# Last attention of an eight-block network: both units' products with values moved together, and a third buffer for the turned exponentials

## The diff under test

The products with values of a sequence's first unit no longer stand behind the second unit's turn. They stand in the first unit of the next sequence, behind its scores and directly ahead of the second unit's products. Only the last sequence keeps the old place. The turned exponentials have three buffers in place of two, and the copy into one waits for the values three units back.

```diff
-        expT = sb3("expT", [P, 2, 8, P])
+        expT = sb3("expT", [P, 3, 8, P])
...
-                                             expT[:, u % 2, i, :], start=True, stop=True)
+                                             expT[:, u % 3, i, :], start=True, stop=True)
                     m.then_inc(summed, 1)
...
                     if h == 0:
                         if u > 0:
+                            values(u - 2)
                             values(u - 1)
                         if b + 2 < NB:
                             turn_x(b + 2)
...
                         turn(u)
                         if u == UNITS - 1:
                             turn_rows(0)
-                        values(u - 1)
+                            values(u - 1)
...
-                    need(act, summed, u - 1)
-                    nc.scalar.copy(expT[:, u % 2, :, :], K.T[:, :, :].rearrange("p a (h k) -> p (a h) k", k=P)).then_inc(turned_copied, 1)
+                    need(act, summed, u - 2)
+                    nc.scalar.copy(expT[:, u % 3, :, :], K.T[:, :, :].rearrange("p a (h k) -> p (a h) k", k=P)).then_inc(turned_copied, 1)
```

## The program it belongs to

```python
def _L3_xattn_ref(memory, query, b, seq_len):
    UNITS, NUM_HEADS, MASK_VALUE = 128, 16, -1000000000000.0
    k_mem, v_mem = jnp.split(memory, 2, axis=2)          # memory: (32, 128, 256)
    Q = _split_heads(query, NUM_HEADS) * dh ** (-0.5)    # query: layernorm(x), (32, 128, 128)
    Kh = _split_heads(k_mem, NUM_HEADS)
    Vh = _split_heads(v_mem, NUM_HEADS)
    logits = jnp.einsum('bhqd,bhkd->bhqk', Q, Kh) + b
    valid = (jnp.arange(S)[None, :] < seq_len[:, 0:1]).astype(jnp.float32)
    logits = logits + MASK_VALUE * (1.0 - valid)[:, None, None, :]
    weights = jax.nn.softmax(logits, axis=-1)
    out = jnp.einsum('bhqk,bhkd->bhqd', weights, Vh)
    return out.transpose(0, 2, 1, 3).reshape(B, S, UNITS)
...
x = x + jnp.tanh(g_xattn[3]) * _L3_xattn_ref(ctx_2048, _layernorm(x, axis=-1), L3_xattn_b, itok_Bx1_68_817)
x = x + jnp.tanh(g_ffn[3]) * _L3_ffn_ref(...)
```

## Where the time went without the edit

| | before |
|---|---|
| median of three runs | 1422.09 us |
| the profiled execution's own time | 1423.95 us |
| its span in the trace | 1422.1 us |
| granted TensorE clock, mean | 0.964 |
| busy, share of the span | PE 93%, PEld 70%, DVE 76%, ACT 49%, POOL 46% |
| busy in 1250 to 1300 us, of 50.00 us | PE 50.00, PEld 30.88, DVE 44.53, ACT 39.83, POOL 38.47 |
| granted clock from 1110, 1160, 1200 us on | 0.66, 0.83, 1.00 |

### Its profile

How to read it: one execution, slowest core, us unless ns; L and a number is a source line. 1 busy time by engine, 2 the same in 40 slices (tenths; PEclk the granted TensorE clock), 3 DMA queues, 4 the chain that set the end, 5 groups by cost and what they waited for, 6 DMA issues and landing times. The chain is left out here.

```text
span 1422.1 us, 28838 instructions
## 1 busy us (share of the span) xinstructions
PE 1329.3 (93%) x11035; PEld 996.0 (70%) x11043; DVE 1076.6 (76%) x2381; ACT 694.9 (49%) x1094; POOL 650.0 (46%) x838
## 2 busy tenths in 40 slices
PE   6999979999899889999999999999975689999998
PEld 4677747777666578888888878888864545666666
DVE  5888756877788658888888888887655669888832
ACT  3666634445433134444444444444432537888843
POOL 3555527443355514444444444444341046878631
PEclk9999979999999999999999999999997669999999
DMA  7252114231222300000000011110000000000001
GB/s 222 86 169 72 49 59 131 111 120 61 62 62 69 83 22 23 24 23 24 23 24 24 23 38 38 47 33 9 1 1 8 3 11 13 12 14 13 7 23 37
DMA packets 57498, 66.51 MB, mean 47 GB/s; under 512 B 8538, under 2 KB 44228, under 8 KB 56980
## 3 DMA queue, kind: packets, MB, share of 16 engines
q1 hardware_dynamic: 56096, 64.15, 15.0%
q10 hardware_dynamic: 1268, 0.53, 0.2%
HBM read 62.09 MB, written 2.49 MB: 45 GB/s over the span
## 5 line engine op out<-in xcount | busy, mean ns | idle before, releaser
L2288 POOL TENSOR_TENSOR l_exp<-l_exp,l_rec 128x1024 f32<-128x1024 f32 x64 | 121.4, 1897 | 315.4 <-DVE l_rec L2107 315.4
L1967 PE MATMUL J<-ctxT,w_wkv 128*128 128x128 f32 x1024 | 126.3, 283 | 2.7 <-DVE l_gbias L2083 2.7
L1967 PEld LDWEIGHTS J<-ctxT,w_wkv 128*128 128x128 f32 x1024 | 120.2, 196 | 6.7 <-issue 3.0
L1980 PE MATMUL J<-w_wkv,ctxT 128*128 128x512 f32 x256 | 120.7, 594 | 0.0
L2105 DVE TENSOR_REDUCE l_rec<-l_exp 128x8 f32<-128x1032 f32 x64 | 78.6, 1228 | 47.6 <-ACT l_exp L2235 47.6
L2091 DVE TENSOR_REDUCE l_top<-S 128x8 f32<-128x1024 f32 x64 | 78.0, 1219 | 27.8 <-PE S L2007 27.3
L2230 ACT COPY l_qT<-J 128x512 f32<-128x512 f32 x64 | 37.5, 586 | 114.2 <-PE J L1995 114.2
L2221 ACT ACTIVATE l_kT<-J,l_neg_nullk 128x512 f32<-128x512 f32 x64 | 43.5, 680 | 88.1 <-PE J L1967 88.0
L3171 ACT ACTIVATE l_exp<-l_exp 128x1024 f32<-128x1024 f32 x64 | 67.7, 1058 | 38.1 <-DVE l_exp L3036 38.1
L2027 PEld LDWEIGHTS O<-l_expT,l_vals 128*64 128x64 f32 x1024 | 54.9, 137 | 33.5 <-ACT l_expT L2239 29.8
L2235 ACT ACTIVATE l_exp<-l_exp 128x1032 f32<-128x1032 f32 x64 | 68.2, 1065 | 20.4 <-DVE l_exp L2097 19.1
(11 more groups left out here) (483 smaller groups left out, 3488.9 us busy)
## 6 DMA issues: line engine op xcount, KB each, us to landing
m_spread<-m_kept SPq DMA_DIRECT2D x32, 512.0 KB, 5.5
ctxT<-in_ctxT SPq DMA_DIRECT2D x64, 128.0 KB, 3.7
m_spread<-m_kept SPq DMA_DIRECT2D x32, 256.0 KB, 4.8
l_fold_w<-in_up_w SPq DMA_DIRECT2D x9, 512.0 KB, 4.0
l_fold_w<-in_down_w SPq DMA_DIRECT2D x9, 512.0 KB, 3.8
ctx<-in_ctx SPq DMA_DIRECT2D x8, 512.0 KB, 5.1
w_wkv<-in_L_xattn_Wkv SPq DMA_DIRECT2D x1, 2048.0 KB, 8.2
l_kT<-in_ctxT SPq DMA_DIRECT2D x64, 32.0 KB
```

The costliest lines, as they stand in the source:

```text
L1967: m = nc.tensor.matmul(K.J[:, i, t * P:(t + 1) * P], K.w["wkv2"][:, j, f:f + P], ctxT[:, b % 4, j, :], start=(j == 0), stop=(j == 1))
L1980: m = nc.tensor.matmul(K.J[:, 0, :], ctxT[:, b % 4, j, :], K.w["wkv2"][:, j, f:f + 512], start=(j == 0), stop=(j == 1))
L2288: nc.gpsimd.tensor_tensor(exp[:, s, :, 0:P], exp[:, s, :, 0:P], bc(rec[:, s, :].unsqueeze(2), [P, NT, P]), ALU.mult)\
```

## Timing with the edit

Change in run time: -0.27%.

| | before | after |
|---|---|---|
| median of 22 runs | 1422.54 us (1418.49 to 1426.29) | 1418.95 us (1413.19 to 1420.96) |
| ratio to before, 95% interval | | 0.9973 (0.9964 to 0.9982) |
| the profiled execution's own time | 1423.95 us | 1416.0 us |
| its span in the trace | 1422.1 us | 1414.2 us |
| busy in 1250 to 1300 us: DVE, ACT, POOL | 44.53, 39.83, 38.47 | 44.95, 40.95, 41.12 |

The change saves 3.6 us. The two profiled executions lie 7.9 us apart, which is more than the change gives: the first turning of x in the last attention starts at 1152.4 us before and at 1148.2 us after, though the kernels are the same up to there. From that turning to the end they take 269.7 us before and 266.0 us after, so 3.7 us less.

A forecast was written before the change was run, and what follows sets the result against it. TensorE was taken to bound the steady part of the last attention. Saving 0.07 to 0.14 us in each of 31 sequences, 2.2 to 4.4 us, a little more at low clock, gave 1418.9 us, range 1416.3 to 1421.6 us.

The forecast's parts named there:

- TensorE sets the pace of the steady part: Last attention, 1225 to 1290 us: the chain of waits is TensorE's groups alone, so other engines matter only if TensorE waits.
- the saving is one change of tile shape per sequence: TensorE's order in each sequence: one values-to-scores border falls away, with a drain of 0.14 us before the next tile shape.
- The border inside the pair: Between the two adjacent groups of values of the same shape: a border remains, estimated at 0 to 0.07 us.
- Each of 31 sequences saves it: Last attention: 0.07 to 0.14 us saved in each of 31 sequences, so 2.2 to 4.4 us.
- The scores cover the copy that the values used to cover: Second unit's turned exponentials: scores run to 1256.63 us, first values to about 1257.06, while the copy ends at 1256.68.
- The third buffer keeps ScalarE's copy from waiting: Turned exponentials: a third buffer spares ScalarE's copy a wait for the values that now come later; no size given.
- A little more where the clock is still low: Sequences run while the clock is still low: a saving a little above the 2.2 to 4.4 us; no size given.
- VectorE follows: VectorE waits 0.65 us per sequence for the turn, so it can follow a period shorter by 0.1 us.
- The rival: ScalarE's queue slips, TensorE waits 0.15 us per sequence for a copied buffer: 1424.5 us; slower by over 0.2%: 0.08.

## Afterwards

### Why the prediction was right, and which step in it was not

**TensorE sets the pace of the steady part, and the saving is one change of tile shape per sequence: right, and shown.** In the new order TensorE works the two groups of products with values of a sequence ("values" below, sixteen matmuls each) directly one after the other. So a change from values to scores falls away once per sequence. This is the main cause of the measured gain: in the steady part a sequence takes 5.83 us in place of 5.97. The prediction took the length of a group of values, 0.57 us, against 0.43 us in which its sixteen matmuls can go four abreast, and put the other 0.14 us down to the drain, in which the last matmuls run out before another tile shape can start. Its reading of the 0.43 us was loose: between 1255.80 and 1256.00 us the slices show 12 matmuls in flight throughout, which says little of how fast four join, and 4 x 0.11 is 0.44. The two groups together confirm it, since they take 0.44 us more than one alone (1.01 against 0.57 us). Counting in the chain of waits the groups that follow one of another shape (transposes use the array as 128x128, scores 33 rows, values 32 columns), the new order has 5 such borders per sequence, the old one 6, and the kernel with x turned between the two groups of values 7. They take 5.83, 5.97 and 6.12 us per sequence: one border costs 0.14 to 0.15 us, with the same matmuls in all three. In whole time the kernel with 7 measured 1427.59 us where before took 1421.59, ratio 1.0042 (1.0029 to 1.0055).

The Trainium skill, TensorEngine Tiling (Array Packing), section Key Properties, states that changing the tiling mode, and not just the tile, drains TensorE. The traces agree: a change between shapes costs 0.14 to 0.15 us here, and between two groups of values of the same shape nothing is seen.

**The border inside the pair, estimated at 0 to 0.07 us: it is about 0.** Two groups of values together take 1.01 us, which is 2 x 0.43 + 0.15. So the saving per sequence was 0.137 us, the upper end of the predicted 0.07 to 0.14, and 31 x 0.137 = 4.2 us. The predicted 1418.9 us lies 3.2 us below the 1422.09 us that it started from, and the measured gain was 3.6 us (1422.54 to 1418.95). That they lie so close is partly luck: the prediction took a smaller saving per sequence, and did not foresee that some of the 4.2 us would be missing in the whole.

**Each of 31 sequences saves it: this term was too large, by three sequences.** The prediction read TensorE's pace from 1225 to 1290 us and used it for all. But over some 22 us near the start of the attention, from about when the clock has risen, the chain of waits runs mostly through VectorE and TensorE stands waiting, so a shorter path through TensorE gives nothing: between the same two groups of transposes there, 3.5 sequences apart, both kernels take 23.7 us, though the new one passes three changes of shape less. The other 28 sequences make 28 x 0.137 = 3.8 us. In the two profiled executions, which had nearly the same time at half clock in this attention (21.4 and 21.6 us), it took 3.7 us less from its first turning of x to the end of the kernel.

**The scores cover the copy that the values used to cover: right, and it matters.** The copy of a sequence's second unit of turned exponentials ends 0.06 us after the first group of values starts, and the second group comes 0.37 us after that. With the pair put directly ahead of the scores instead, the borders are as few but TensorE stands 0.74 us per sequence for the copy, and the kernel took 1439.13 us, ratio 1.0125 (1.0109 to 1.0141).

**The third buffer keeps ScalarE's copy from waiting: this step was wrong.** The new kernel has three buffers for the turned exponentials in place of two. The third frees nothing. When a sequence's first unit is copied, both groups of values of the sequence before stand ahead of the turn that this copy waits for, so its buffer is already read; only two turned units are ever open. The new order with two buffers has the same 5.83 us per sequence. It first took 1420.29 us, ratio 1.000 (0.999 to 1.001), but run beside the new kernel on one chip it took 1419.57 us, the new kernel 1419.68. The old order with three buffers kept its 5.97 us, and took 1420.18 us, ratio 0.9991 (0.9980 to 1.0002). So the gain per sequence comes from the order alone; in whole time the runs leave room for some tenths of a microsecond from the buffer, at most about one.

**A little more where the clock is still low: right, and too small to count.** At half clock (the lower of TensorE's two levels, 1.2 GHz) a group of values takes 1.01 us, and the two together 1.86 us, so a sequence saves 0.16 us in place of 0.137. Only one sequence of the profiled executions falls there.

**In whole time the gain is smaller than the 3.8 us, and for this the cause is in part open.** It was 3.6 us in the first comparison (22 runs each), and only 1.4 us in a second one (1421.12 to 1419.68 us, ratio 0.9990, 0.9976 to 1.0003), where it isn't clear of the noise. By the second alone the change would be under 0.2%, which the prediction gave a chance of 0.36. One thing that differs from run to run is how long TensorE is granted half its clock around the start of this attention: within the 30 us from 1145 us, the mean granted clock was 0.60 in a profiled execution of the kernel before and 0.77 in one of the new kernel. A line through the times and mean clocks of 123 runs gives 0.71 us per 0.001 of mean clock. Brought to one mean clock by it, the new order gains about 3 us, by estimate (1422.4 to 1422.6 us with the old order, 1418.7 to 1419.7 us with the new one, each to 0.5 or 0.7 us). The runs of the new order also had a lower mean clock, 0.964 to 0.965 in four groups of runs against 0.967 to 0.968 in three of the old order, which at that slope is one to two us given back. Why the two orders differ in that, when much of the half-clock time lies ahead of the changed code, is open; so is what is left between 3 and 3.8 us.

**VectorE follows: right in the steady part.** Its wait for the turn shrank from 0.65 to 0.53 us per sequence and didn't vanish. In the 22 us named above it could not follow. The rival, a TensorE wait of 0.15 us per sequence for a copied buffer, didn't come about in the steady part. Its 1424.5 us was also added up wrongly: 1422.09 + 5 - 3 is 1424.1 us.

### What to carry to other kernels

Where the chain of waits is TensorE throughout, and only over the stretches in which it is, count its changes of tile shape as well as its matmuls: putting groups of one shape next to each other saves one drain each, here 0.14 us of a 5.97 us period. Put the merged group where other TensorE work covers the copies that feed it, or the wait costs five times what the drain gives back. Before adding a buffer for a new order, list which earlier step already stands ahead of the one that refills it; and before trusting a gain of 0.3% in whole time, compare the periods in the traces and the mean clocks.

### What the runs showed of the hardware

The wait table can change its name for an interval with nothing gained. These are rows of the waits from 1170 to 1350 us (who waited for whom: us in total, times, longest), before:

```profile
PEld O L2723 <- ACT l_expT L3176: 22.7, 29, 1.5
...
PEld O L2723 <- issue: 4.9, 29, 0.2
```

and after:

```profile
PEld O L2723 <- issue: 22.3, 31, 0.8
...
PEld O L2723 <- ACT l_expT L3177: 1.3, 2, 0.8
```

The weight loads of the values stand idle 0.76 us behind the scores' weight loads in both kernels, while TensorE's matmuls run on. Before, ScalarE's copy happened to end in that interval and is named as its releaser. Apart from 0.7 us in which the matmuls waited too, once, these 22.7 us were no cost, and their disappearance isn't the gain: with the two transposes of x put between the groups of values they are gone too (1.7 us are left), and that kernel is slower than the one before.

A group that follows its own shape pays no drain: eight transposes take 0.87 us behind transposes and 1.02 us behind values. The scores seem to pay a little more, by an estimate: at the pace of the transposes (eight of 128 columns in 0.87 us) their two pairs of 512-column matmuls would take 0.87 us, and they take 1.06 us. No run has scores behind scores to show it.
